# Scan kernel on eight cores: the second channel half walks the state pairs backwards and uses the B and C rows that already lie in the buffers

## The chip, the cores and the metric

The kernel runs on all 8 cores of one Trainium2 chip. Each core computes a quarter of one image's output and needs nothing from the others. The metric is the device time of the slowest core in microseconds. The median of three runs of the kernel before is 1895.12 us (1893.42 to 1897.4).

## The reference, cut to what matters

Two state-space scans (two directions) run over a permuted sequence of 4096 tokens; their outputs are gathered and multiplied by a 1x1 convolution. In the scan, every one of 512 channels has 16 states. B and C are 16 rows each per direction and are the same for all channels:

```
x_dbl = x @ x_proj;  dt, Bs, Cs = split(x_dbl)        # Bs, Cs: (tokens, 16)
delta = softplus(dt @ dt_w + dt_b);  A = -exp(A_log)
for every token t:
    h = h * exp(delta[t] * A) + (delta[t] * x[t]) * Bs[t]    # h: 512 channels x 16 states
    y[t] = sum over the states of h * Cs[t]
out = ((y + x * D) * silu(z)) @ out_proj
```

## The kernel before

The sequence is cut into 8 chunks of T = 512 tokens, for two directions: 16 units. The 512 channels lie as 4 blocks of 128 partitions, in two halves of two blocks. A unit has 16 steps; a step g (0 to 255, s = g mod 16 is its place in the unit) handles one half and one pair of states, so 4 blocks of 128x512 numbers. Steps s = 0 to 7 take the first half with state pairs 0 to 7, steps s = 8 to 15 take the second half with pairs 0 to 7 again.

What a step does, by engine:

- **GpSimd (POOL)**: L1284 multiplies u (delta times x) by the B rows into one of 5 buffers hb, 128x2048 numbers in one instruction; it counts the semaphore bu_ready. I call this product the B product of step g. At the head of step g POOL also multiplies two blocks of step g - 3 by the C rows (L1214, times_c), unless step g - 3 is one of those that VectorE does alone (vector_alone: mostly s = 2, 5, 7, 9, 12, 15). So in steps s = 5, 8, 10, 12, 15 and 2 the POOL has only the B product. At some steps it also issues indirect gathers, and twice in a unit it makes the next u (L1223, after the steps s = 2 and s = 12).
- **ScalarE (ACT)**: exp(delta * A) into PSUM (L1144), and in between most small work. **VectorE (DVE)**: 4 scans (L1349), and the C product of the other two or all four blocks (L1355). **TensorE (PE)**: transposes and sums of the results into PSUM (L824), projections.
- **SyncE (SP)** issues nearly all transfers, in the order of its program. A load of rows for one step is 512 KB: two rows of bc_scr in HBM, sent to 128 partitions. B has 2 buffers (B_RING), C has 4 (C_RING). Before step g's B row is issued (L676), SP waits until the B product of step g - 2 is done, since that frees the buffer. Before step g's C row (L686), it waits until the C products of step g - 4 are done on POOL and DVE.

SP's loop over g has this order: load_b(g), load_c(g - 1), then the permutation matrix pieces that fall due at g (L613, 512 KB each, up to two at a step), token stores (L621, s = 3, 7, 11, 15), store_y (L626, 512 KB of results to HBM, at s = 7 and s = 15), a load of x at s = 12. The wait in load_b is thereby also what paces all these: they follow the B product of step g - 2.

Of the kernel before, what the change touches and what calls it, by code (L numbers as in the profile page):

```python
# [12 lines left out]
P = 128  # L13
# [4 lines left out]
DIN, DS, DTR, TAPS = 512, 16, 16, 4  # L18
T = 512
NCH = L // T  # L20
# [5 lines left out]
UNITS = DIRS * NCH  # L26
# [45 lines left out]
def vector_alone(n):  # L72

    if n == 0:
        return (1, 3, FIRST_SILU_AFTER, 9, 12, 15)
    return (2, SILU_AFTER, 9, 12, 15) if n in (GATHER_UNITS, NCH - 1) else (2, SILU_AFTER, 7, 9, 12, 15)


def vector_blocks(g):
    n, s = divmod(g, STEPS_PER_UNIT)  # L80
    return BLOCKS if s in vector_alone(n) else BLOCKS - 2


def find_steps():
# [416 lines left out]
def scan_phase(nc, t, lay, y_ps, da_ps, g_ps, xt_scr, xn_scr, y_scr, bc_scr, rows, perm, perm_set, out_st, again_out, all_sems, again):  # L501
# [13 lines left out]
    u, y_tok, proj, state = lay.u, lay.y_tok, lay.proj, lay.state  # L515
# [56 lines left out]

    def state_of(g, b):
        n, s = divmod(g, STEPS_PER_UNIT)
        half, pair = divmod(s, PAIRS)
        return state[n // NCH], 2 * pair + b // 2, KH * half + b % 2

    def rows_done(i):

# [38 lines left out]
    def sync_program(sp):  # L618
# [45 lines left out]
        else:  # L664
            weights.load_x(sp, t, 0)
            weights.load_projections(sp, t, 0)
            for b in range(2):
                sp.dma_start(x_in[b], xt_scr[b].rearrange("p (k n) -> p k n", k=KD)).then_inc(x_ld[b], 16)
        def load_b(g):
            n, s = divmod(g, STEPS_PER_UNIT)  # L670
            first = 2 * (s % PAIRS)
            if s == 0:
                sp.wait_ge(bc_out, 16 * (n + 1))
            if g >= B_RING:
                sp.wait_ge(bu_ready, g - B_RING + 1)
            sp.dma_start(b_bc[g % B_RING], bc_scr[n, first:first + 2].rearrange("(o s) t -> o (s t)", o=1).to_broadcast([P, 2 * T])  # L676
                         ).then_inc(b_ld[g % B_RING], 16)

        def load_c(g):
            n, s = divmod(g, STEPS_PER_UNIT)  # L680
            first = DS + 2 * (s % PAIRS)
            if g >= C_RING:
                if pool_times_c(g - C_RING):
                    sp.wait_ge(hc_pool, pool_times_c(g - C_RING))
                sp.wait_ge(hc_vector, vector_times_c(g - C_RING, BLOCKS))
            sp.dma_start(c_bc[g % C_RING], bc_scr[n, first:first + 2].rearrange("(o s) t -> o (s t)", o=1)  # L686
                         .to_broadcast([P, 2 * T])).then_inc(c_ld[g % C_RING], 16)


        for g in range(UNITS * STEPS_PER_UNIT):  # L690
            load_b(g)
            if g:
                load_c(g - 1)
            if not again:
                for j in RELOAD_AT.get(g, ()):
                    load_piece(sp, j)
                if g == 2:
                    for i in range(TC, EARLY_TILES):
                        store_x(i)
# [506 lines left out]
    def gpsimd_program(pool):  # L1206
        def times_c(g):
            first = vector_blocks(g)
            if first == BLOCKS:
                return  # L1210
            h = hb[g % RING][:, first:]
            pool.wait_ge(saved, saves(g))
            pool.wait_ge(c_ld[g % C_RING], 16 * (g // C_RING + 1))
            nc.gpsimd.tensor_tensor(h, h, c_bc[g % C_RING][:, T:].unsqueeze(1).to_broadcast([P, BLOCKS - first, T]),  # L1214
                                    ALU.mult).then_inc(hc_pool, 1)

        def times_step(n, half):
# [54 lines left out]
        for n in range(UNITS):  # L1272
            for s in range(STEPS_PER_UNIT):
                g = n * STEPS_PER_UNIT + s
                half = s // PAIRS
                if g >= C_LAG:
                    times_c(g - C_LAG)
                pool.wait_ge(u_ready, HALVES * n + half + 1)
                pool.wait_ge(b_ld[g % B_RING], 16 * (g // B_RING + 1))
                if g >= RING:  # L1280
                    pool.wait_ge(summed, g - RING + 1)
                both = u[:, KH * half:KH * (half + 1)].unsqueeze(1).to_broadcast([P, 2, KH, T])
                rows_b = b_bc[g % B_RING].rearrange("p (s t) -> p s t", s=2).unsqueeze(2).to_broadcast([P, 2, KH, T])
                nc.gpsimd.tensor_tensor(hb[g % RING].rearrange("p (s k) t -> p s k t", s=2), both, rows_b,  # L1284
                                        ALU.mult).then_inc(bu_ready, 1)
                if s == 2:
                    times_step(n, 1)
                if n + 1 < UNITS and s == 12:
                    times_step(n + 1, 0)
                if not again:  # L1290
                    if g in Z_ROWS_AT:
                        gather_z(Z_ROWS_AT[g])
                    if g in Y_ROWS_AT:
                        gather_y(Y_ROWS_AT[g])
                    if g in GATE_AT:
                        gate(GATE_AT[g])
                    for i in range(EARLY_TILES, NEYE):
                        if FIND_AT[i] + GATHER_LATER == g:
                            if i < NT:
                                gather_x(i)  # L1300
                            gather_value(i)
                    if GATHER_UNITS * STEPS_PER_UNIT <= g < GATHER_UNITS * STEPS_PER_UNIT + EARLY_TILES:
                        gather_value(g - GATHER_UNITS * STEPS_PER_UNIT)
                    if n == FLAG_UNIT and s == 2:
                        pool.wait_ge(value_got, 16 * NEYE)
                        nc.gpsimd.tensor_scalar(lay.hit, lay.vals, 1.0, None, ALU.is_equal).then_inc(hit_ready, 1)
                    if n == FLAG_UNIT and s == 10:
# [16 lines left out]
    def vector_program(dve):  # L1324
# [25 lines left out]
                                         ALU.mult, ALU.add).then_inc(scanned, 1)  # L1350

        def times_c(g, b):
            dve.wait_ge(c_ld[g % C_RING], 16 * (g // C_RING + 1))
            dve.wait_ge(scanned, BLOCKS * g + b + 1)
            nc.vector.tensor_tensor(hb[g % RING][:, b], da_ps[:, b], c_bc[g % C_RING][:, b // 2 * T:(b // 2 + 1) * T],  # L1355
                                    ALU.mult).then_inc(hc_vector, 1)

        nc.vector.memset(x_pre[:, :, 0:PAD], 0.0).then_inc(pad_clear, 1)
# [239 lines left out]
```

## Time and profile before

| | |
|---|---|
| median of 3 runs | 1895.12 us |
| profiled execution | 1890.03 us |
| its span, slowest core (core 4) | 1888.2 us |
| spans of the eight cores | 1875.5 to 1888.2 us |
| POOL busy | 1728.5 us, 92% |
| DVE busy | 1703.3 us, 90% |
| ACT busy | 1425.8 us, 76% |
| PE busy | 1340.5 us, 71% |
| moved by DMA | 463.19 MB, mean 245 GB/s |

The span runs from the first to the last instruction. The profiled execution lasted 1.8 us longer than its span. "Busy" is the union of an engine's instructions; a wait is the idle time just ahead of an instruction, and what ended it is inferred from semaphores.

### The profile page before, as it was taken

The numbers are of one execution on the slowest core, as the hardware profiler recorded it, in microseconds if no ns is written. First come the engines' busy times: TensorE is split into PE (matmuls) and PEld (weight loads), VectorE is DVE, ScalarE is ACT, GpSimd is POOL, SyncE is SP. The second block draws the span as 40 slices with busy tenths as digits, with TensorE's granted clock in tenths as the row PEclk, the third lists the DMA queues.
The fourth block names the chain that finished last, engine by engine and source line by source line (L and its number), as shares of the span: only waits on it lengthen the run. The fifth ranks groups of instructions, "written<-read, shape, count | busy, mean of one in ns | idle before, by whom it ended". The sixth has DMA issues, their size and how long they took to land.

```text
span 1888.2 us, 24674 instructions; the slowest of 8 cores (1875.5 to 1888.2 us)
## 1 busy us (share of the span) xinstructions
PE 1340.5 (71%) x7554; PEld 933.8 (49%) x7554; DVE 1703.3 (90%) x1883; ACT 1425.8 (76%) x2998; POOL 1728.5 (92%) x577
## 2 busy tenths in 40 slices
PE   1767786868678585856868686777768776776575
PEld 1335455546455454535555554545455554545354
DVE  0079899999999999999999999999999999999994
ACT  3478787777778787787878878887887878887653
POOL 0089999999999999999999999999999999999994
PEclk9978887978788697877869887888979887887888
DMA  8968888898898888779887878988888889887552
GB/s 253 301 218 265 274 252 259 247 253 230 273 274 231 258 252 248 257 218 280 254 250 237 250 248 259 272 243 269 240 265 250 257 247 264 266 240 228 168 183 80
DMA packets 149885, 463.19 MB, mean 245 GB/s; under 512 B 19920, under 2 KB 41680, under 8 KB 149744
## 3 DMA queue, kind: packets, MB, share of 16 engines
q1 hardware_dynamic: 141072, 444.59, 79.0%
q0 software_dynamic: 5120, 10.52, 1.8%
q10 hardware_dynamic: 3552, 6.42, 1.0%
q8 instruction: 62, 1.02, 0.2%
q14 instruction: 79, 0.65, 0.1%
HBM read 434.20 MB, written 27.26 MB: 244 GB/s over the span
## 4 chain that ended last, share of the span: by engine, by line
POOL 40%; DMA 40%; issue 8%; DVE 4%; PE 4%; ACT 2%; SPq 1%; POOLq 0%; ACTq 0%; DVEq 0%
DMA arena<-bc_scr 38%; POOL arena L1284 33%; POOL arena L1214 4%; PE g_ps L800 2%; DVE da_ps L1349 1%; DVE arena L1349 1%; DMA arena<-spiral_dram 1%; POOL arena L1260 1%; DVE arena L1355 1%; SPq L601 1%; POOL arena L1223 1%; PE g_ps L790 1%; PE y_ps L824 0%; DMA arena<-x_tok_dram,rows 0%; PE y_ps L879 0%
## 5 line engine op out<-in xcount | busy, mean ns | idle before, releaser
L1284 POOL TENSOR_TENSOR arena<-arena 128x2048 f32<-128x2048 f32 x256 | 1158.7, 4533 | 20.0 <-issue 14.7
L1349 DVE TENSOR_TENSOR_SCAN da_ps<-da_ps,arena 128x512 f32<-128x512 f32 x700 | 860.4, 1273 | 57.2 <-POOL arena L1284 37.5
L1144 ACT ACTIVATE da_ps<-arena 128x512 f32<-128x512 f32 x1024 | 685.0, 684 | 17.1 <-ACT arena L956 0.4
L824 PE MATMUL y_ps<-arena 128*128 128x128 f32 x4096 | 597.2, 310 | 73.3 <-POOL arena L1214 72.2
L824 PEld LDWEIGHTS y_ps<-arena 128*128 128x128 f32 x4096 | 555.9, 163 | 174.9 <-POOL arena L1214 79.6
L1355 DVE TENSOR_TENSOR arena<-da_ps,arena 128x512 f32<-128x512 f32 x700 | 443.8, 676 | 2.0 <-DMA arena<-bc_scr 1.8
L1349 DVE TENSOR_TENSOR_SCAN arena<-da_ps,arena 128x512 f32<-128x512 f32 x324 | 396.8, 1266 | 1.0 <-ACT da_ps L1144 1.0
L1214 POOL TENSOR_TENSOR arena<-arena 128x1024 f32<-128x1024 f32 x162 | 382.0, 2358 | 1.1 <-ACT arena L1021 0.5
L1014 ACT ACTIVATE arena<-da_ps 128x2 f32<-128x2 f32 x350 | 58.8, 168 | 265.3 <-DVE arena L1355 256.8
L800 PE MATMUL g_ps<-arena 128*128 128x512 f32 x512 | 231.8, 595 | 9.0 <-ACT arena L939 7.4
L991 ACT ACTIVATE arena<-arena 128x1024 f32<-128x1024 f32 x192 | 200.6, 1045 | 0.0
L790 PE MATMUL g_ps<-arena 128*128 128x512 f32 x256 | 131.3, 660 | 26.8 <-ACT arena L939 23.3
L742 PE MATMUL g_ps<-arena 128*128 128x2 bf16 x1536 | 50.9, 166 | 138.2 <-issue 98.9
L811 PE MATMUL g_ps<-arena 16*128 16x512 f32 x128 | 97.8, 893 | 69.8 <-ACT arena L956 64.2
L800 PEld LDWEIGHTS g_ps<-arena 128*128 128x128 f32 x512 | 92.0, 189 | 105.7 <-issue 93.2
L838 PE MATMUL y_ps<-arena 128*128 128x128 f32 x512 | 83.4, 327 | 60.8 <-ACT arena L1036 60.8
L742 PEld LDWEIGHTS g_ps<-arena 128*128 128x128 bf16 x1536 | 48.9, 104 | 150.5 <-issue 126.0
L838 PEld LDWEIGHTS y_ps<-arena 128*128 128x128 f32 x512 | 77.7, 235 | 70.2 <-issue 65.4
L806 PE MATMUL g_ps<-arena 128*48 128x512 f32 x128 | 91.9, 886 | 27.4 <-issue 27.4
L1255 POOL DMA_INDIRECT arena<-x_tok_dram,rows x32 | 31.6, 987 | 77.9 <-ACT arena L920 74.3
L790 PEld LDWEIGHTS g_ps<-arena 128*128 128x128 f32 x256 | 52.9, 219 | 85.7 <-issue 56.8
L1223 POOL TENSOR_TENSOR arena<-arena 128x1024 f32<-128x1024 f32 x32 | 75.5, 2360 | 17.6 <-DVE arena L1328 17.6
(97 smaller groups left out, 1001.0 us busy)
## 6 DMA issues: line engine op xcount, KB each, us to landing
arena<-bc_scr SPq DMA_DIRECT2D x512, 512.0 KB, 6.8
arena<-spiral_dram SPq DMA_DIRECT2D x216, 512.0 KB, 9.3
arena<-despiral_dram SPq DMA_DIRECT2D x64, 512.0 KB, 8.1
y_scr<-arena SPq DMA_DIRECT2D x32, 512.0 KB, 9.3
xt_scr<-arena ACTq DMA_DIRECT2D x8, 512.0 KB, 7.4
xn_scr<-arena SPq DMA_DIRECT2D x32, 128.0 KB, 9.0
arena<-xt_scr SPq DMA_DIRECT2D x8, 512.0 KB, 8.9
arena<-in_proj_dram SPq DMA_DIRECT2D x2, 512.0 KB, 20.2
```

The costliest lines, as they stand in the source:

```text
L742: m = nc.tensor.matmul(bank[:, 0:2], high, lay.places_bf[:, b], start=(b == 0), stop=(b == NT - 1))
L790: m = nc.tensor.matmul(bank, lay.w_in[:, k, col:col + P], moving, start=(k == 0), stop=(k == KD - 1))
L800: m = nc.tensor.matmul(bank, lay.conv_diag[:, j, a], x_pre[:, j, a:a + T], start=(a == 0), stop=(a == TAPS - 1))
L811: m = nc.tensor.matmul(bank, lay.w_dt[W:W + DTR, j * P:(j + 1) * P], proj[W:W + DTR], start=True, stop=True)
L824: m = nc.tensor.matmul(sums_at(q, b % KH), hb[g % RING][:, b, q * P:(q + 1) * P], ident, is_transpose=True, start=False, stop=last, skip_g ...
L838: m = nc.tensor.matmul(sums_at(q, k), xs[n % 2][:, at, q * P:(q + 1) * P], lay.skip_diag[n // NCH][:, at], start=(k == 0 and q % 2 == 0), ...
L991: nc.scalar.activation(piece, piece, ACT.Exp, scale=-3e38, accum_out=lay.zeros[:, p.cell:p.cell + 1]).then_inc(counted, 1)
L1144: nc.scalar.activation(da_ps[:, b], delta(n, k), ACT.Exp, scale=a_neg[n // NCH][:, k, st:st + 1]).then_inc(da_ready, 1)
L1214: nc.gpsimd.tensor_tensor(h, h, c_bc[g % C_RING][:, T:].unsqueeze(1).to_broadcast([P, BLOCKS - first, T]), ALU.mult).then_inc(hc_pool, 1)
L1284: nc.gpsimd.tensor_tensor(hb[g % RING].rearrange("p (s k) t -> p s k t", s=2), both, rows_b, ALU.mult).then_inc(bu_ready, 1)
L1349: nc.vector.tensor_tensor_scan(h, da_ps[:, b], hb[g % RING][:, b], where[:, st, k:k + 1], ALU.mult, ALU.add).then_inc(scanned, 1)
L1355: nc.vector.tensor_tensor(hb[g % RING][:, b], da_ps[:, b], c_bc[g % C_RING][:, b // 2 * T:(b // 2 + 1) * T], ALU.mult).then_inc(hc_vector, 1)
```

## The change

The order of the pairs in the second half is turned round: steps s = 8 to 15 take pairs 7 to 0. So the last rows of the first half are the first of the second. B rows of steps s = 8 and 9 and C rows of steps s = 8 to 11 are not loaded: they lie in the buffers still. Buffers are chosen by functions (b_slot, c_slot) in place of g mod 2 and g mod 4, and each wait for a landing counts the loads of its buffer so far. In the steps without a B row, SP waits for the B product of step g - 2 all the same and issues nothing. In SP's loop load_c(g - 1) stands ahead of load_b(g).

```
+def pair_of(s):
+    return s if s < PAIRS else STEPS_PER_UNIT - 1 - s
+def b_slot(g):
+    n, s = divmod(g, STEPS_PER_UNIT)
+    return (pair_of(s) + n) % B_RING
+def c_slot(g):
+    n, s = divmod(g, STEPS_PER_UNIT)
+    slot = pair_of(s) % C_RING
+    return slot if n % 2 == 0 else C_RING - 1 - slot
+def loads_b(g):
+    return not PAIRS <= g % STEPS_PER_UNIT < PAIRS + B_RING
+def loads_c(g):
+    return not PAIRS <= g % STEPS_PER_UNIT < PAIRS + C_RING
...
         def load_b(g):
+            if not loads_b(g):
+                sp.wait_ge(bu_ready, g - B_RING + 1)
+                return
             n, s = divmod(g, STEPS_PER_UNIT)
-            first = 2 * (s % PAIRS)
+            first = 2 * pair_of(s)
...
         def load_c(g):
+            if not loads_c(g):
+                return
...
         for g in range(UNITS * STEPS_PER_UNIT):
-            load_b(g)
             if g:
                 load_c(g - 1)
+            load_b(g)
...
-                pool.wait_ge(b_ld[g % B_RING], 16 * (g // B_RING + 1))
+                pool.wait_ge(b_ld[b_slot(g)], 16 * B_LOADS[g])
...
-            dve.wait_ge(c_ld[g % C_RING], 16 * (g // C_RING + 1))
+            dve.wait_ge(c_ld[c_slot(g)], 16 * C_LOADS[g])
```

B_LOADS and C_LOADS are lists: how many loads of step g's buffer there have been up to g.

## Rows read from the trace of the kernel before

**Rows 1.** The page: busy times of the engines; the chain's shares by engine and line.
```profile
PE 1340.5 (71%) x7554; PEld 933.8 (49%) x7554; DVE 1703.3 (90%) x1883; ACT 1425.8 (76%) x2998; POOL 1728.5 (92%) x577
...
POOL 40%; DMA 40%; issue 8%; DVE 4%; PE 4%; ACT 2%; SPq 1%; POOLq 0%; ACTq 0%; DVEq 0%
DMA arena<-bc_scr 38%; POOL arena L1284 33%; POOL arena L1214 4%; PE g_ps L800 2%; DVE da_ps L1349 1%; DVE arena L1349 1%; DMA arena<-spiral_dram 1%; POOL arena L1260 1%; DVE arena L1355 1%; SPq L601 1%; POOL arena L1223 1%; PE g_ps L790 1%; PE y_ps L824 0%; DMA arena<-x_tok_dram,rows 0%; PE y_ps L879 0%
```

**Rows 2.** Groups, core 4: busy us, mean ns | idle before, releasers.
```profile
L1284 POOL TENSOR_TENSOR arena<-arena 128x2048 f32<-128x2048 f32 x256 | 1158.7, 4533 | 20.0 <-issue 14.7 <-DMA arena<-bc_scr 2.6 <-PE y_ps L824 1.5
L1349 DVE TENSOR_TENSOR_SCAN da_ps<-da_ps,arena 128x512 f32<-128x512 f32 x700 | 860.4, 1273 | 57.2 <-POOL arena L1284 37.5 <-ACT da_ps L1144 19.1 <-issue 0.3
...
L1214 POOL TENSOR_TENSOR arena<-arena 128x1024 f32<-128x1024 f32 x162 | 382.0, 2358 | 1.1 <-ACT arena L1021 0.5
```

**Rows 3.** DMA: queue (packets, MB, share); issues of rows (KB, us to landing).
```profile
q1 hardware_dynamic: 141072, 444.59, 79.0%
...
arena<-bc_scr SPq DMA_DIRECT2D x512, 512.0 KB, 6.8
```

**Rows 4.** Timeline of POOL, core 4, unit 4, steps 7 and 8.
```profile
596.02 2.34 POOL L1214 TENSOR_TENSOR arena<-arena 128x1024 f32<-128x1024 f32 x1
598.33 4.53 POOL L1284 TENSOR_TENSOR arena<-arena 128x2048 f32<-128x2048 f32 x1
603.77 4.51 POOL L1284 TENSOR_TENSOR arena<-arena 128x2048 f32<-128x2048 f32 x1 [0.91 <-issue]
```

**Rows 5.** Timeline of SP, core 4, the issues ahead of step 8.
```profile
589.33 0.79 SPq L626 DMA_DIRECT2D y_scr<-arena  x1
596.08 0.32 SPq L676 DMA_DIRECT2D arena<-bc_scr  x1
```

**Rows 6.** Issue to landing, core 4: L676 (B), L686 (C), L626 (y_scr).
```profile
DMA to landing us min/median/max: 3.6/6.2/11.4
...
DMA to landing us min/median/max: 4.5/7.3/12.3
...
DMA to landing us min/median/max: 3.0/8.6/12.8
```

**Rows 7.** Waits of POOL, core 4: us in total, times, longest.
```profile
POOL arena L1284 <- issue: 14.7, 15, 1.9
...
POOL arena L1284 <- DMA arena<-bc_scr: 2.6, 1, 2.6
```

**Rows 8.** Timeline of POOL, core 4: first and last wait at step 8.
```profile
271.05 4.51 POOL L1284 TENSOR_TENSOR arena<-arena 128x2048 f32<-128x2048 f32 x1 [1.26 <-issue]
...
1682.06 4.52 POOL L1284 TENSOR_TENSOR arena<-arena 128x2048 f32<-128x2048 f32 x1 [1.32 <-issue]
```

**Rows 9.** Waits of POOL, core 7 (two rows) and core 3.
```profile
POOL arena L1284 <- issue: 16.4, 18, 1.8
...
POOL arena L1284 <- DMA arena<-bc_scr: 3.4, 3, 1.5
...
POOL arena L1284 <- issue: 17.1, 19, 2.1
```

**Rows 10.** Timeline of POOL, core 7: waits at steps 8, 11 and 0.
```profile
156.47 9.05 POOL L1284 TENSOR_TENSOR arena<-arena 128x2048 f32<-128x2048 f32 x2 [0.86 <-issue]
...
178.39 9.03 POOL L1284 TENSOR_TENSOR arena<-arena 128x2048 f32<-128x2048 f32 x2 [1.34 <-DMA arena<-bc_scr]
...
1097.57 4.54 POOL L1284 TENSOR_TENSOR arena<-arena 128x2048 f32<-128x2048 f32 x1 [1.37 <-issue]
```

**Rows 11.** Spans and granted clock by core.
```profile
core 3: 1887.3 us, clock 0.825
core 4: 1888.2 us, clock 0.830
...
core 6: 1883.3 us, clock 0.823
core 7: 1887.0 us, clock 0.824
```

More of the change, by code:

```diff
@@ L81, in vector_blocks, with loads_so_far @@
     return BLOCKS if s in vector_alone(n) else BLOCKS - 2
+def pair_of(s):
[11 more added lines that the diff above has]
+    return not PAIRS <= g % STEPS_PER_UNIT < PAIRS + C_RING
+def loads_so_far(loads, slot):
+    so_far, seen = [], {}
+    for g in range(UNITS * STEPS_PER_UNIT):
+        if loads(g):
+            seen[slot(g)] = seen.get(slot(g), 0) + 1
+        so_far.append(seen[slot(g)])
+    return so_far
+B_LOADS, C_LOADS = loads_so_far(loads_b, b_slot), loads_so_far(loads_c, c_slot)
 def find_steps():
@@ L574, in state_of @@
         n, s = divmod(g, STEPS_PER_UNIT)
-        half, pair = divmod(s, PAIRS)
-        return state[n // NCH], 2 * pair + b // 2, KH * half + b % 2
+        return state[n // NCH], 2 * pair_of(s) + b // 2, KH * (s // PAIRS) + b % 2
     def rows_done(i):
@@ L675, in load_b @@
                 sp.wait_ge(bu_ready, g - B_RING + 1)
-            sp.dma_start(b_bc[g % B_RING], bc_scr[n, first:first + 2].rearrange("(o s) t -> o (s t)", o=1).to_broadcast([P, 2 * T])
-                         ).then_inc(b_ld[g % B_RING], 16)
+            sp.dma_start(b_bc[b_slot(g)], bc_scr[n, first:first + 2].rearrange("(o s) t -> o (s t)", o=1).to_broadcast([P, 2 * T])
+                         ).then_inc(b_ld[b_slot(g)], 16)
         def load_c(g):
+            if not loads_c(g):
+                return
             n, s = divmod(g, STEPS_PER_UNIT)
-            first = DS + 2 * (s % PAIRS)
+            first = DS + 2 * pair_of(s)
             if g >= C_RING:
@@ L685, in load_c @@
                 sp.wait_ge(hc_vector, vector_times_c(g - C_RING, BLOCKS))
-            sp.dma_start(c_bc[g % C_RING], bc_scr[n, first:first + 2].rearrange("(o s) t -> o (s t)", o=1)
-                         .to_broadcast([P, 2 * T])).then_inc(c_ld[g % C_RING], 16)
+            sp.dma_start(c_bc[c_slot(g)], bc_scr[n, first:first + 2].rearrange("(o s) t -> o (s t)", o=1)
+                         .to_broadcast([P, 2 * T])).then_inc(c_ld[c_slot(g)], 16)
         for g in range(UNITS * STEPS_PER_UNIT):
-            load_b(g)
             if g:
                 load_c(g - 1)
+            load_b(g)
             if not again:
@@ L1212, in times_c @@
             pool.wait_ge(saved, saves(g))
-            pool.wait_ge(c_ld[g % C_RING], 16 * (g // C_RING + 1))
-            nc.gpsimd.tensor_tensor(h, h, c_bc[g % C_RING][:, T:].unsqueeze(1).to_broadcast([P, BLOCKS - first, T]),
+            pool.wait_ge(c_ld[c_slot(g)], 16 * C_LOADS[g])
+            nc.gpsimd.tensor_tensor(h, h, c_bc[c_slot(g)][:, T:].unsqueeze(1).to_broadcast([P, BLOCKS - first, T]),
                                     ALU.mult).then_inc(hc_pool, 1)
@@ L1282, in gpsimd_program @@
                 both = u[:, KH * half:KH * (half + 1)].unsqueeze(1).to_broadcast([P, 2, KH, T])
-                rows_b = b_bc[g % B_RING].rearrange("p (s t) -> p s t", s=2).unsqueeze(2).to_broadcast([P, 2, KH, T])
+                rows_b = b_bc[b_slot(g)].rearrange("p (s t) -> p s t", s=2).unsqueeze(2).to_broadcast([P, 2, KH, T])
                 nc.gpsimd.tensor_tensor(hb[g % RING].rearrange("p (s k) t -> p s k t", s=2), both, rows_b,
@@ L1352, in times_c @@
         def times_c(g, b):
-            dve.wait_ge(c_ld[g % C_RING], 16 * (g // C_RING + 1))
+            dve.wait_ge(c_ld[c_slot(g)], 16 * C_LOADS[g])
             dve.wait_ge(scanned, BLOCKS * g + b + 1)
-            nc.vector.tensor_tensor(hb[g % RING][:, b], da_ps[:, b], c_bc[g % C_RING][:, b // 2 * T:(b // 2 + 1) * T],
+            nc.vector.tensor_tensor(hb[g % RING][:, b], da_ps[:, b], c_bc[c_slot(g)][:, b // 2 * T:(b // 2 + 1) * T],
                                     ALU.mult).then_inc(hc_vector, 1)
```

## The prediction

> **What bounds the kernel now.** I read the busy times first, then the chain, then the groups, then the waits of the busiest engine, then its timeline beside SP's. POOL is busy 1728.5 us of 1888.2 and DVE 1703.3 [rows 1]. The chain gives POOL 40% and DMA another 40%, nearly all of it rows of bc_scr [rows 1]. Read alone, this says that half of the kernel waits for rows. The groups say otherwise: the 256 B products (1158.7 us) had only 20.0 us of idle time ahead of them, and the 162 C products of POOL 1.1 us [rows 2]. The chain steps back through a row's landing whenever that was the last event ahead of a POOL instruction, even where POOL was still busy with the one before it. So POOL's own work is the bound, at a fixed 4.53 and 2.36 us apiece. DVE is close behind, and it waits for POOL: 37.5 us of its idle time ahead of the scans was ended by L1284, 19.1 by ACT [rows 2].
>
> What can be won is POOL's waiting time. On core 4 it is 14.7 us in 15 waits "issue" and 2.6 us in one put down to the row [rows 7]. "Issue" is a landing too: in [rows 4] the B product of step 8 in unit 4 could have started at 602.86 and started at 603.77, and its row had been issued at 596.08 [rows 5], 7.7 us earlier, where the median row takes 6.2 us to land [rows 6]. The row of a step is issued at the end of the B product two steps back, so its time window is two POOL steps less one product. At step 8, where POOL has no C product, that is 2.34 + 4.53 = 6.8 us. Steps 0, 5, 12 and 15 have the same narrow window. A median of 6.2 against 6.8 is enough on average and too little where something slow stands in the queue. Ahead of step 8's row stands the store of y, issued at 589.33 [rows 5], and stores of y take 8.6 us [rows 6]. The same store stands ahead of step 0's row. On core 4 twelve of the waits are at step 8 and sum to 12.9 us, from 1.26 us in unit 1 to 1.32 us in unit 14 [rows 8].
>
> The slowest core sets the time, and cores 3 and 7 are within 1.2 us of core 4 [rows 11]. Core 7's waits are 16.4 + 3.4 = 19.8 us, and core 3's 17.1 and a little [rows 9]; theirs are spread differently. I sorted core 7's by step: step 8 has 5 (4.3 us), steps 10 and 11 have 5 (4.6 us), step 0 has 9 (7.3 us); [rows 10] show one of each kind. Core 3 is like it: 6.7 us at step 8, 3.5 us at step 11.
>
> **The change part by part.**
>
> *B rows of steps 8 and 9 not loaded.* The B product of step 8 finds its row in the buffer, landed since step 7. Its waits go entirely: 12.9 us on core 4, 4.3 on core 7, 6.7 on core 3. Nothing else is late there: POOL's other operands have held it 1.5 us in the whole run (the PE wait in [rows 2]). Step 9 waited nowhere, so nothing is gained there.
>
> *Less traffic in steps 8 to 11.* Per unit 2 of 16 B rows and 4 of 16 C rows are gone, 96 of 512 in all. The queue of SP was busy 79.0% of the span for 444.59 MB [rows 3]; 0.524 MB of that is 1.76 us of all its engines. The row of step 11 had two rows and up to two matrix pieces ahead of it within the same window; now at most one row and the pieces. A wait of 1.3 us [rows 10] is smaller than one transfer's 1.76 us. I expect most of the waits at steps 9 to 12 to go: from 0 (these rows were late for a reason outside the queue, such as the other cores' reads) to 4.6 us on core 7, 3.5 on core 3, 0.5 on core 4. I take half for the sum, since the timeline doesn't say what delayed each of them.
>
> *Order, C ahead of B.* C of step g - 1 waits for the C products of step g - 5. POOL does these at the head of step g - 2, so 4.53 us before the B product g - 2 ends and B of step g may be issued; DVE's are earlier still. So the C row leaves SP 4.5 to 7 us earlier than before, right behind the stores or 2.4 us after the last B row, and then SP waits for the B row's turn as before. B rows are issued at the same points. Of what is queued behind load_c: load_b(g), then pieces and stores of step g. They are held only if the C wait ended later than the B wait, which this order of POOL's products excludes. What C gains: DVE's C products waited 1.8 us for rows in the whole run, on an engine that waits for POOL anyway: nothing in the time. What B may lose: between two B issues there was always one C row in the queue and there still is one, only another step's. At the narrow steps it is issued 4.53 us ahead of the B row, and by 1.76 us a transfer it is mostly out of the way. Bounds: 0 us a row, to the full difference of C's and B's landing, 7.3 - 6.2 = 1.1 us [rows 6]. I take 0, as the row of the same queue with a C in it lands at 6.2 today; 1.1 is the second rival.
>
> *SP pacing itself without a row.* The wait in steps 8 and 9 is for the same count as before, so pieces and stores go out at the same points. No instruction is added on another engine. The waits for landings are the same in number. Cost 0; both ends are 0, since SP had been waiting at this place for POOL in any case.
>
> *The turned order of pairs* leaves each step's instructions, shapes and dependences as they are (the state that a step continues is the one of the same step a unit before). Cost 0.
>
> **The sum.** With the waits of step 8 gone core 7 ends at 1887.0 - 4.3 = 1882.7 us, core 3 at 1880.6, core 4 at 1875.3; core 6, at 1883.3 [rows 11], needs to lose only 0.6 us of its own, and the four cores not listed are shorter than 1882.7 already and lose waits too. The slowest is then 1882.7, 5.5 less than 1888.2. With half of those at 10 and 11 it is 1882.7 - 2.3 = 1880.4; with all, 1878.1, a gain of 10.1. I take 1880.4, rounded to a gain of 8 us. Core 4's own 13 us don't count: they make another core the slowest. DVE had 57.2 us of idle time ahead of its scans, so it doesn't become the bound for 8 us. The profiled execution lasted 1890.0 us and the median is 1895.1, 5.1 more; the gain is taken off the median: 1887.
>
> **The rivals.**
>
> 1. *All rows land sooner.* With less traffic in the whole unit, also the waits at 0, 5 and 15 go. Then each core loses all its waits: core 4 1888.2 - 17.3 = 1870.9, core 7 1867.2. Gain 17.3 us, 1878. [...] Against it: steps 0 and 15 lie 4 to 8 steps behind the lighter stretch and see the same queue as before. The Trainium skill (DMA: Bandwidth & Descriptors, Latency and other measured facts) says that a lighter load on HBM makes the fixed part of a transfer smaller; by that rule this rival would be the likelier. Here the shortest B row took 3.6 us and the median 6.2 [rows 6], so there is room for it.
>
> 2. *C in front makes B late (slower).* The mechanism: at the narrow steps 0, 2, 5, 12 and 15, whose window is 6.8 us, a C row stands in the queue ahead of the B row where it stood behind it. If it costs B the 1.1 us, the median row lands at 7.3, 0.5 us late, at 5 steps of 16 units: 40 us, less the 8 won: 32 us slower, 1927. Half of that is 12 us slower, 1907. It decides from the point where the queue is still at work on the C row 4.53 us after its issue; C rows land 7.3 us after issue today. The Trainium skill (the same page, Queues, rings and completion order) says that on each DMA engine a ring's descriptors are taken in the order of issue, which speaks for it. Against it: the count of transfers between two B rows is unchanged, and the 79% share of the queue [rows 3] leaves it gaps.
>
> 3. *The waits come back elsewhere (no change).* The slowest core keeps its step 0 waits (7.3 us on core 7), the B row of step 10 becomes the first late one after the store of y, or a core gets by chance what core 4 had. Then 0 to 3.8 us are won: 1893. For it: the waits move from core to core, 4.3 us at step 8 on one and 12.9 on another. Against it: step 10's window has a C product and two B products, 9.1 us or more, and only pieces in front.
>
> 4. *The chain is right*, and rows are 38% of the span: 96/512 of that is 0.19 x 0.38 x 1888 = 134 us, 1761. Only 17 us of waiting [rows 7] contradict it.
>
> **How the numbers follow.** The forecast (gain 5.5 to 10 us) has 0.48, rival 1 has 0.15, rival 2 0.10, rival 3 0.25, rival 4 0.02. About 0.2% (3.8 us) is what a measurement tells from no change. Faster: 0.48 + 0.15 + 0.02 = 0.65; same 0.25; slower 0.10. The range leaves out rivals 2 and 4 (0.12) and reaches to the two others: 1878 to 1895. The forecast's own range is 1885 to 1890.
>
> **What would show it.** Right: no wait ahead of L1284 at steps 8 to 10; POOL's waits for rows down from 17 to 20 us to about 5 to 12 on each core; L676 issues 224, L686 192, median landing of C unchanged or shorter; POOL's busy time the same. Wrong: waits of about 0.5 us or more at many steps 0, 5, 12 and 15, and B's median landing above 6.8 us (rival 2); SP waiting long at L686 for DVE or POOL with B issued later than the product two steps back; or the same sum of waits, only at other steps (rival 3). If POOL's busy time or 4.53 us a product changed, the bound was not what I took it for.

## The result and the profile after

The changed kernel takes 1900.13 us (median of 20 runs, 1890.44 to 1923.49) beside 1894.66 us for the kernel before (20 runs). The ratio is 1.0039 [1.0023, 1.0054]: slower by 0.39%, some 7.4 us, where 8 us less were forecast. The profiled execution has a span of 1903.2 us on core 1.

The page of the changed kernel: span, busy times, SP's queue (packets, MB, share of time), the chain's shares by engine and the transfers of rows.

```profile
span 1903.2 us, 24540 instructions; the slowest of 8 cores (1875.4 to 1903.2 us)
PE 1365.4 (72%) x7554; PEld 949.9 (50%) x7554; DVE 1703.7 (90%) x1883; ACT 1426.1 (75%) x2998; POOL 1728.9 (91%) x577
q1 hardware_dynamic: 127248, 394.25, 69.2%
POOL 45%; DMA 30%; issue 12%; DVE 5%; PE 4%; ACT 3%; SPq 1%; POOLq 0%; ACTq 0%; DVEq 0%
arena<-bc_scr SPq DMA_DIRECT2D x416, 512.0 KB
```

POOL and DVE are busy as long as before [rows 1]. The queue's share fell from 79.0% to 69.2% [rows 3]. So the change did what it says, and the time still rose. The groups of core 1, busy us and mean ns, then idle us ahead of them and what ended it:

```profile
L1326 POOL TENSOR_TENSOR arena<-arena 128x2048 f32<-128x2048 f32 x256 | 1158.5, 4534 | 37.5 <-issue 31.1 <-DMA arena<-bc_scr 4.3 <-PE y_ps L866 1.3
L1391 DVE TENSOR_TENSOR_SCAN da_ps<-da_ps,arena 128x512 f32<-128x512 f32 x700 | 860.6, 1273 | 74.5 <-POOL arena L1326 50.9 <-ACT da_ps L1186 22.9
```

These answer to the rows of L1284 and L1349 in [rows 2]: the product takes the same time, its idle time is 37.5 us where it was 20.0, and DVE waits longer for it. The timeline of POOL on core 1 (start us, us, instruction, idle before) at the end of unit 0 and at step 8 of unit 4:

```profile
199.71 4.52 POOL L1326 TENSOR_TENSOR arena<-arena 128x2048 f32<-128x2048 f32 x1
...
206.62 4.55 POOL L1326 TENSOR_TENSOR arena<-arena 128x2048 f32<-128x2048 f32 x1
211.12 2.36 POOL L1256 TENSOR_TENSOR arena<-arena 128x1024 f32<-128x1024 f32 x1
217.72 4.53 POOL L1326 TENSOR_TENSOR arena<-arena 128x2048 f32<-128x2048 f32 x1 [4.24 <-issue]
...
603.37 2.36 POOL L1256 TENSOR_TENSOR arena<-arena 128x1024 f32<-128x1024 f32 x1
605.67 9.00 POOL L1326 TENSOR_TENSOR arena<-arena 128x2048 f32<-128x2048 f32 x2
```

The last line is the products of steps 7 and 8 of unit 4 without a gap; before, 0.91 us was lost there [rows 4]. The line with 4.24 is step 0 of unit 1: it waited 4.24 us. Its row in SP's timeline of the same core:

```profile
197.46 0.32 SPq L716 DMA_DIRECT2D arena<-bc_scr  x1
...
200.71 1.34 SPq L663 DMA_DIRECT2D y_scr<-arena  x1
202.15 1.07 SPq L728 DMA_DIRECT2D arena<-bc_scr  x1
204.31 0.32 SPq L716 DMA_DIRECT2D arena<-bc_scr  x1
204.68 0.66 SPq L650 DMA_DIRECT2D arena<-spiral_dram  x1
205.44 0.69 SPq L728 DMA_DIRECT2D arena<-bc_scr  x1
```

B of step 0 was issued at 204.31, right behind the product two steps back (the line of 199.71), as before. The product that needed it began 13.4 us later. The median B row (L716) takes 5.8 us on core 4 (6.2 before [rows 6]), the median C row (L728) 7.7 (7.3 before):

```profile
DMA to landing us min/median/max: 3.3/5.8/11.8
...
DMA to landing us min/median/max: 3.5/7.7/15.5
```

I summed the waits ahead of the B product by step over all 256 steps and eight cores, from the timeline. In us per core:

| kernel | step 0 | step 1 | step 8 | step 10 | step 11 | step 15 | all steps |
|---|---|---|---|---|---|---|---|
| before | 4.2 | 0.2 | 6.5 | 0.5 | 2.5 | 0.8 | 17.0 |
| after | 14.0 | 3.0 | 0.0 | 1.9 | 0.0 | 1.9 | 22.7 |

The steps that were forecast to lose their waits lost them (9 us). Step 0, of which nothing was forecast, took 9.8 us more, and step 1 another 2.8. "All steps" counts the waits for PE too, which are 4.2 us per core after and 0.8 before: those at step 10 and most at step 15 are of this kind. For rows alone the sums are some 16 us per core before and 18 after. So the mean moved little, but the slowest core sets the time, and the waits for rows are now spread unevenly: 35.5 us on core 1 and 8.6 on core 3, where no core had more than 19.8 before. These waits are for the row itself: 43 of the 102 have a landing on record, and in all 43 the product began within 0.3 us of it, mostly 0.12 us after. The question is why the rows of step 0 are late, when they are issued at the same point into a queue with less in it.

### The profile page after: what moved, and what is told of

Read it like the earlier page. It is cut to its first block, busy times and chain, and to the rows that moved or that the text cites. A ratio compares the mean times of both kernels' runs of the same rounds, so it can differ in the third digit from the quotient of the medians.

```text
span 1903.2 us, 24540 instructions; the slowest of 8 cores (1875.4 to 1903.2 us)
## 1 busy us (share of the span) xinstructions
PE 1365.4 (72%) x7554; PEld 949.9 (50%) x7554; DVE 1703.7 (90%) x1883; ACT 1426.1 (75%) x2998; POOL 1728.9 (91%) x577
## 3 DMA queue, kind: packets, MB, share of 16 engines
q1 hardware_dynamic: 127248, 394.25, 69.2%
## 4 chain that ended last, share of the span: by engine, by line
POOL 45%; DMA 30%; issue 12%; DVE 5%; PE 4%; ACT 3%; SPq 1%; POOLq 0%; ACTq 0%; DVEq 0%
POOL arena L1326 35%; DMA arena<-bc_scr 28%; POOL arena L1256 6%; DVE arena L1391 2%; DVE da_ps L1391 2%; DVE arena L1397 1%; DMA arena<-spiral_dram 1%; POOL arena L1302 1%; SPq L638 1%; PE g_ps L842 1%; ACT da_ps L1186 1%; POOL arena L1265 1%; PE g_ps L853 1%; PE y_ps L866 1%; PE g_ps L832 0%
## 5 line engine op out<-in xcount | busy, mean ns | idle before, releaser
L1326 POOL TENSOR_TENSOR arena<-arena 128x2048 f32<-128x2048 f32 x256 | 1158.5, 4534 | 37.5 <-issue 31.1
L866 PE MATMUL y_ps<-arena 128*128 128x128 f32 x4096 | 601.8, 312 | 76.1 <-POOL arena L1256 74.4
L866 PEld LDWEIGHTS y_ps<-arena 128*128 128x128 f32 x4096 | 560.6, 163 | 178.6 <-POOL arena L1256 81.2
L842 PE MATMUL g_ps<-arena 128*128 128x512 f32 x512 | 238.2, 609 | 8.7 <-ACT arena L981 5.7
L832 PE MATMUL g_ps<-arena 128*128 128x512 f32 x256 | 138.1, 689 | 26.7 <-ACT arena L981 22.5
L842 PEld LDWEIGHTS g_ps<-arena 128*128 128x128 f32 x512 | 94.0, 193 | 108.7 <-issue 96.2
L880 PE MATMUL y_ps<-arena 128*128 128x128 f32 x512 | 86.9, 336 | 55.5 <-ACT arena L1078 55.5
L880 PEld LDWEIGHTS y_ps<-arena 128*128 128x128 f32 x512 | 81.1, 244 | 65.3 <-issue 61.1
L848 PE MATMUL g_ps<-arena 128*48 128x512 f32 x128 | 87.9, 851 | 24.4 <-issue 24.3
L832 PEld LDWEIGHTS g_ps<-arena 128*128 128x128 f32 x256 | 55.1, 227 | 90.0 <-issue 62.6
## 6 DMA issues: line engine op xcount, KB each, us to landing
arena<-spiral_dram SPq DMA_DIRECT2D x216, 512.0 KB, 13.6
arena<-in_proj_dram SPq DMA_DIRECT2D x2, 512.0 KB, 18.3
```

Source lines behind the costliest of these rows:

```text
L832: m = nc.tensor.matmul(bank, lay.w_in[:, k, col:col + P], moving, start=(k == 0), stop=(k == KD - 1))
L842: m = nc.tensor.matmul(bank, lay.conv_diag[:, j, a], x_pre[:, j, a:a + T], start=(a == 0), stop=(a == TAPS - 1))
L866: m = nc.tensor.matmul(sums_at(q, b % KH), hb[g % RING][:, b, q * P:(q + 1) * P], ident, is_transpose=True, start=False, stop=last, skip_g ...
L880: m = nc.tensor.matmul(sums_at(q, k), xs[n % 2][:, at, q * P:(q + 1) * P], lay.skip_diag[n // NCH][:, at], start=(k == 0 and q % 2 == 0), ...
```

## The experiments

Each ratio is to the kernel before, in the same call. "Step 0: 5.9" is the mean wait per core ahead of the B product of step 0, as in the table, from one profiled execution of each kernel. "All steps" includes waits for PE, which differ from run to run (9.7 us of 21.2 in e5, 6.2 of 14.8 in e4, 9.7 of 18.3 in e14, 1.5 of 4.4 in e9).

### The parts alone: order, rows left out, direction

Three theories stood first. The order theory: C ahead of B makes B late. The load theory: with rows left out in one half the queue's load is uneven, and that costs at step 0. The address theory: the backward walk reads rows that get in each other's way. (Their letters in the expectations are O, L and A, and D for the later form of A.)

**e1**, the kernel before with the order alone:

```
-            load_b(g)
             load_c(g - 1)
+            load_b(g)
```

> The kernel before with load_c(g - 1) ahead of load_b(g) in SP's loop and nothing else changed; all 512 rows are loaded. Theory O (order): in the changed kernel the row of step 0 is late because the C row of step 15 now stands behind the store of y and ahead of it; then this kernel has the step 0 waits of the changed one (14 us a core, against 4.2 before) and step 8, which also follows a store of y, has as much: 10 to 25 us slower than before. Theory L (uneven load): the order is harmless, and it is the missing rows of steps 8 to 11 that let the transfers bunch up later; then this kernel is within 3 us of the one before and its step 0 waits stay near 4 us.

Measured 0.9946 [0.9925, 0.9968], 1880.55 us. Step 0: 0.3, step 8: 1.5, step 11: 0.0.

```profile
L1284 POOL TENSOR_TENSOR arena<-arena 128x2048 f32<-128x2048 f32 x256 | 1158.7, 4534 | 24.6 <-PE y_ps L824 19.5 <-issue 4.0 <-DMA arena<-bc_scr 0.3
```

Most of the idle time in this row (core 2) is for PE, which is told of at the end. For rows it has 4.3 us, before 17.3 on core 4 [rows 2]; over the eight cores the means are 4.3 and some 16. So the order makes the kernel faster, by some 10 us, and the order theory is out. The load theory, which had this kernel within 3 us of the one before, didn't have the gain either. SP's timeline shows what it changed. The kernel before (core 4) issues the C row (L686) 0.42 us after the B row (L676):

```profile
212.65 0.32 SPq L676 DMA_DIRECT2D arena<-bc_scr  x1
213.07 0.38 SPq L686 DMA_DIRECT2D arena<-bc_scr  x1
```

In e1 the C row mostly goes 2.3 us after one B row and 4.5 us ahead of the next (core 4):

```profile
214.08 0.32 SPq L676 DMA_DIRECT2D arena<-bc_scr  x1
216.38 0.32 SPq L686 DMA_DIRECT2D arena<-bc_scr  x1
220.86 0.32 SPq L676 DMA_DIRECT2D arena<-bc_scr  x1
```

**e2**, the changed kernel with B ahead of C again: the rest of the change.

> The changed kernel with load_b(g) ahead of load_c(g - 1) again; the backward walk and the 96 rows saved stay. Theory O: no waits at steps 8 to 11, step 0 back at about 4 us a core (7 at most): 5 to 10 us faster than before. Theory L: step 0 waits stay near 14 us and step 1 near 3 us, and the time is that of the changed kernel, 4 to 8 us slower than before.

Measured 1.0045 [1.0019, 1.0072], 1906.58 us; step 0: 13.0, step 8: 0.0, all steps 24.2. The loss is in the reuse or the turned walk. Core 6:

```profile
L1326 POOL TENSOR_TENSOR arena<-arena 128x2048 f32<-128x2048 f32 x256 | 1158.6, 4535 | 32.9 <-issue 27.3 <-PE y_ps L866 2.6 <-DMA arena<-bc_scr 1.9
```

**e6** tells these two apart. It leaves out the same loads as e2, in the forward walk, so steps 8 to 11 compute with rows that don't belong to them: its result is wrong, and only its time is of use. The buffers are g mod 2 and g mod 4 again (not shown):

```
 def pair_of(s):
-    return s if s < PAIRS else STEPS_PER_UNIT - 1 - s
+    return s % PAIRS
```

> B ahead of C as in the kernel before; the second half walks forwards as before, but its steps 8, 9 (B) and 8 to 11 (C) load nothing and use whatever rows lie there, so these steps compute with wrong rows. Transfers are those of e2_reuse_only (96 fewer), at the addresses of the kernel before. Theory T (the thinned traffic does it): step 0 waits near 13 us a core and 4 to 10 us slower than before, as e2_reuse_only. Theory A (the order of addresses does it: the backward walk ends on the rows of pair 0, and the next unit begins with pair 0 again, so that four transfers in a row read the same offsets): step 0 waits about 4 us, and with no waits at steps 8 to 11, 5 to 10 us faster than before.

Measured 0.9951 [0.9928, 0.9974], 1884.63 us; step 0: 5.9, step 8: 0.0, all steps 11.4.

```profile
L1323 POOL TENSOR_TENSOR arena<-arena 128x2048 f32<-128x2048 f32 x256 | 1158.1, 4533 | 14.1 <-issue 10.0 <-DMA arena<-bc_scr 1.6 <-PE y_ps L863 1.6
```

That is 9.3 us less than before: the forecast of 8, from the same steps. The load theory falls, as the load is the same as in e2 and step 0 waits 5.9 us, not 13.

**e7** is the reverse: the kernel before, with pairs backward and every row loaded.

```
-        return state[n // NCH], 2 * pair + b // 2, KH * half + b % 2
+        return state[n // NCH], 2 * pair_of(s) + b // 2, KH * (s // PAIRS) + b % 2
...
-            first = 2 * (s % PAIRS)
+            first = 2 * pair_of(s)
```

> The kernel before with the second half backwards and every row loaded, B ahead of C: the addresses of e2_reuse_only, the traffic of the kernel before. Theory A: step 0 waits near 13 us a core, 8 to 15 us slower than before. Theory T: step 0 waits near 4 us and the time that of the kernel before within 4 us.

Measured 1.0096 [1.0061, 1.013], 1910.59 us; step 0: 8.3, step 8: 8.3, step 12: 3.2, all steps 26.7.

```profile
L1288 POOL TENSOR_TENSOR arena<-arena 128x2048 f32<-128x2048 f32 x256 | 1159.0, 4535 | 40.7 <-issue 37.2 <-DMA arena<-bc_scr 1.2 <-PE y_ps L828 0.8
```

The turned walk alone costs 0.96%, some 18 us, with every row loaded and no wait, instruction or order of issue touched. Only the addresses differ, those of the rows and of the states that go with them. The expectation named the direction rightly and missed the sizes: it had 8 to 15 us and 13 us at step 0. Step 0 has 4 us more than before; steps 8 (6.5 before) and 12 (0.1 before) have most of the rest, and the 3.2 us at step 12 aren't explained.

### The store of y ahead of step 0

**e3, e4, e5, e8** move the store of y in front of step 0's row two steps forward: in the changed kernel, in e2, in the kernel before and in e1.

```
-STORE_Y_LOW, STORE_Y_HIGH, LOAD_X = 15, 7, 12
+STORE_Y_LOW, STORE_Y_HIGH, LOAD_X = 13, 7, 12
```

> The changed kernel with the store of y of the first half issued at step 13 in place of 15, so that what follows it is the row of step 14, which has the widest window. Theory O in its full form (store of y, then C, then B): the step 0 waits fall from 14 us to under 5 us and the kernel is 5 to 12 us faster than before. If the C row alone, without the store, delays B: step 0 waits fall by less than half. Theory L: the waits move to steps 14 to 0 and their sum stays above 18 us a core.

> B ahead of C, 96 rows saved, and the store of y of the first half at step 13. Theory O: like e2_reuse_only, with the remaining step 0 waits gone as well: 9 to 14 us faster than before, the fastest of the four. Theory L: no better than e3_after_y13, still 10 us or more of waits a core around the end of a unit.

> The kernel before with the store of y of the first half at step 13 in place of 15 and nothing else. If that store is what makes the row of step 0 late, its 4.2 us of waits a core fall under 1.5 and the kernel is 2 to 5 us faster. If it isn't, they stay and the time is the same.

> The kernel before with C ahead of B and the store of y of the first half at step 13; all rows loaded. e1_order_only left almost no wait at step 0 (0.3 us a core), so the moved store has nothing to win there: within 3 us of e1_order_only, about 10 us faster than before. If the store also holds up what is not seen as a wait at step 0, up to 5 us more.

| kernel | ratio | median us | step 0 | all steps |
|---|---|---|---|---|
| e3 | 0.998 [0.9957, 1.0002] | 1890.68 | 5.6 | 11.8 |
| e4 | 0.9983 [0.9958, 1.0007] | 1891.17 | 3.1 | 14.8 |
| e5 | 0.9983 [0.9957, 1.001] | 1890.77 | 0.7 | 21.2 |
| e8 | 0.9927 [0.9901, 0.9952] | 1878.64 | 0.5 | 5.8 |

With the store away the changed kernel has 5.6 us at step 0 instead of 14.0, so the store has a part in it. It isn't the whole: e3 keeps 13.6 and 8.5 us there on cores 6 and 7, and the same store stood ahead of step 0 before. In time e3, e4 and e5 win only 3 to 4 us, with intervals that reach 1, where e3 and e4 were expected to win 5 or more.

### The addresses

In bc_scr a row pair is 4 KB. In a unit, B's pair p lies at 4p KB and C's at 32 + 4p, and the next unit begins at 64. The backward walk ends a unit on pair 0 and begins the next with pair 0. So the four transfers of rows around the edge, with stores and matrix pieces between them, read at 0 (B of step 15), 32 (C of 15), 64 (B of step 0) and 96 KB (C of 0): all equal modulo 32 KB. In the forward walk B goes from 28 to 64.

**e9** puts two unused rows behind each unit, which makes the step from unit to unit 68 KB, and changes nothing else. **e10** is e9 with the store of y at 13.

```
-        bc_scr = nc.dram_tensor("bc_scr", (UNITS, W, T), F32).ap()
+        bc_scr = nc.dram_tensor("bc_scr", (UNITS, W + 2, T), F32).ap()
...
-                act.dma_start(bc_scr[n], proj[0:W]).then_inc(bc_out, 16)
+                act.dma_start(bc_scr[n, 0:W], proj[0:W]).then_inc(bc_out, 16)
```

> The changed kernel with two unused rows (4 KB) behind each unit's 32 rows of bc_scr, so that a unit's rows begin 68 KB behind the last one's and not 64 KB; rows within a unit stay where they are. Theory D (distance): a B and a C transfer in flight at once slow each other where their rows lie 32 KB apart; in the changed kernel C of step 15 (pair 0 of unit n) and B of step 0 (pair 0 of unit n + 1) do. The pad makes it 36 KB: step 0 waits fall from 14 us a core to 7 or less and the kernel is 5 to 10 us faster than before. Theory S (sequence): what hurts is something else in the backward walk, such as descending addresses or four transfers of pair 0 in a row: no effect, 5 to 9 us slower than before.

> The changed kernel with the pad and the store of y of the first half at step 13. Theory D: nearly no waits left (under 4 us a core), 12 to 16 us faster than before, level with e8_order_y13 or a little better. Theory S: like e3_after_y13, 2 to 6 us faster than before.

Measured: e9 0.9924 [0.9906, 0.9942], 1879.19 us; step 0: 1.2, all steps 4.4. e10 0.9912 [0.9897, 0.9927], 1875.97 us; step 0: 0.2. Beside the changed kernel e9 is 0.9924 / 1.0039 = 0.9885, 22 us less (both ratios to the kernel before, from different calls).

```profile
L1326 POOL TENSOR_TENSOR arena<-arena 128x2048 f32<-128x2048 f32 x256 | 1157.6, 4531 | 7.6 <-DMA arena<-bc_scr 3.3 <-issue 2.3 <-PE y_ps L866 1.2
```

SP and POOL of e9 at the same place (core 7), start us and us:

```profile
203.47 0.32 SPq L716 DMA_DIRECT2D arena<-bc_scr  x1
...
205.78 4.54 POOL L1326 TENSOR_TENSOR arena<-arena 128x2048 f32<-128x2048 f32 x1
210.28 2.35 POOL L1256 TENSOR_TENSOR arena<-arena 128x1024 f32<-128x1024 f32 x1
212.59 4.53 POOL L1326 TENSOR_TENSOR arena<-arena 128x2048 f32<-128x2048 f32 x1
```

The row was issued at 203.47, and the product began at 212.59 without waiting: it landed within 9.1 us, where 13.4 passed above. The Trainium skill (DMA: Bandwidth & Descriptors, Latency and other measured facts) tells of copies between HBM tensors whose rows lie a large power of two apart: at 4 MiB they run at about half rate, and 4 KiB of padding restores it; it calls channel aliasing an inference. The smallest distance in that row, 512 KiB, runs at nearly the full rate. By its kind that rule agrees with e9, where 4 KB also cured it; its figures don't carry over, as the distances here are 32 to 128 KB and the loss was there.

**e11** is e7 with the same two rows of padding.

> e7_backward_all (all rows loaded, B ahead of C) with the pad. Two places there have B and C rows 32 KB apart in flight together: step 0 (over the unit's edge) and step 8 (B and C both of pair 7, within a unit); both had 8.3 us of waits a core. The pad mends the first alone. Theory D: step 0 waits back to 4 us, step 8 still near 8 us, 4 to 6 us faster than e7_backward_all. Theory S: both stay and the time too, 14 to 22 us slower than before.

Measured 1.0065 [1.0041, 1.0088], 1904.07 us; step 0: 2.1 (8.3 in e7), step 8: 14.5.

```profile
L1288 POOL TENSOR_TENSOR arena<-arena 128x2048 f32<-128x2048 f32 x256 | 1158.9, 4534 | 30.3 <-issue 24.8 <-PE y_ps L828 2.8 <-DMA arena<-bc_scr 1.4
```

The padding cures step 0 alone. At steps 7 and 8 e7 and e11 read the same two rows of HBM twice in succession, and B and C of pair 7 lie 32 KB apart there; no padding between units parts either. In e11 step 8 has 14.5 us, against 6.5 in the kernel before, and the ratio is still 1.0065. In e7 it has 8.3, little above before, so the size of this isn't known, and which of the two makes it wasn't tried. The changed kernel doesn't load B there.

**e14** is e2 (B ahead of C) with the padding, for the worth of the order where no rows collide.

> The changed kernel with the pad, and B ahead of C as in the kernel before. It has the transfers of e6_skip_forward with the right rows: step 0 waits 4 to 7 us, none at steps 8 to 11, 5 to 11 us faster than before, and 3 to 6 us slower than e9_after_pad, which has C ahead. If the order is worth nothing once the edge is mended, it is level with e9_after_pad, within 2 us.

Measured 0.9963 [0.9941, 0.9986], 1887.61 us; step 0: 3.2. e9 has 0.9924: the order is worth 0.4% here, and 0.5% in e1. With the collision it was worth nothing that can be measured (1.0039 against 1.0045). e14 is also the forecast itself with the right rows and without the collision: some 7 us less than before.

**Which rows collide?** The first form of the address theory (D) named C of step 15, which lies 32 KB from B of step 0. **e13** stores C's pairs two places on (pair p at 32 + 4 ((p - 2) mod 8) KB), which parts C from B and leaves B of step 15 and B of step 0 at 64 KB. **e12** makes the kernel before have 32 KB between the B and C rows issued together at every step (C from 36 KB on, a unit of 72).

```
-            first = DS + 2 * pair_of(s)
+            first = DS + 2 * ((pair_of(s) - 2) % PAIRS)
```

> The kernel before, walking forwards, with its C rows moved 4 KB back in a unit of 36 rows, so that at every step the B row of pair p and the C row of pair p - 1, issued one right behind the other, lie exactly 32 KB apart (28 KB in the kernel before). ScalarE writes the rows of a unit in two transfers in place of one, 16 transfers of 32 KB more in all. Theory D: waits for rows at nearly all the narrow steps 0, 5, 8, 12 and 15, B's landing above 7 us, and 15 to 60 us slower than before. Theory S: the time of the kernel before within 4 us.

> The changed kernel with no pad; within the unit's 16 C rows the pairs are stored two places further on (pair p in the place of pair p - 2, pairs 0 and 1 last), so C of step 15 (pair 0) lies 56 KB into its unit and 8 KB ahead of the next unit's B of step 0; the B rows of steps 15 and 0 stay 64 KB apart. No two rows that are issued next to each other are 32 KB apart. ScalarE writes a unit's rows in three transfers in place of one. Theory D32 (the 32 KB between C and B did it): step 0 waits from 14 us a core to 5 or less, 6 to 14 us faster than before, like e9_after_pad. Theory D64 (the 64 KB between the B rows did it): step 0 waits stay above 10 us and it is 4 to 9 us slower than before.

Measured: e12 1.0101 [1.0058, 1.0143], 1918.78 us; step 0: 9.6, step 5: 1.7, step 8: 14.3, step 12: 1.8, step 15: 2.0, all 33.9. e13 1.0143 [1.0112, 1.0173], 1918.47 us; step 0: 38.3, all 46.1.

```profile
L1286 POOL TENSOR_TENSOR arena<-arena 128x2048 f32<-128x2048 f32 x256 | 1158.5, 4533 | 55.7 <-issue 41.8 <-DMA arena<-bc_scr 10.6 <-PE y_ps L825 2.2
```

```profile
L1328 POOL TENSOR_TENSOR arena<-arena 128x2048 f32<-128x2048 f32 x256 | 1158.1, 4533 | 51.3 <-issue 48.6 <-PE y_ps L866 2.0
```

e13 is against the theory as I had put it: with C parted from B, step 0 is slower by far, and by more than the second case of its expectation (26 us over before, expected 4 to 9). What is left at one residue is B of step 15 with B of step 0 (0 and 64), and C of the same steps (56 and 120). So D became: rows of a unit's last step and the next one's first whose distance is a multiple of 32 KB, B with B and C with C. e12 has the loss, but mainly at steps 0 and 8, which have a store of y ahead, and little at 5, 12 and 15, where I had expected as much. At its edge B goes from 28 to 72 KB, 44 KB apart, so D in its new form doesn't explain its 9.6 us at step 0.

**e15** and **e16** set the step between units in the changed kernel to 96 and 128 KB (W + 16 and W + 32 rows). **e17** is e13 with two rows of padding. **e18** has C of step g - 1 64 KB behind B of step g, which is issued with it, else as e12.

> The changed kernel with 16 unused rows behind each unit: B rows of steps 15 and 0 lie 96 KB apart (64 before the pad), C of step 15 and B of step 0 lie 64 KB apart. If only rows exactly 64 KB apart that are in flight together hurt, whichever they are, step 0 waits stay above 8 us a core through the second pair. If it takes B against B (or C against C) at 64 KB, they fall to 5 us or less and it is 5 to 14 us faster than before. If any distance that is a multiple of 32 KB hurts, they stay as they were, 14 us.

> The changed kernel with 32 unused rows behind each unit: B of step 15 to B of step 0 is 128 KB, C to C 128 KB, C of step 15 to B of step 0 96 KB. If multiples of 64 KB hurt: step 0 waits of 10 us a core or more and 3 to 10 us slower than before. If 64 KB alone hurts: waits of 5 us or less, 5 to 14 us faster than before.

> e13_c_rotated with two unused rows behind each unit: same rotation, same three writes of rows, but no two rows of the same kind 64 KB apart. If the 64 KB made e13's 38 us of waits at step 0: 5 us or less, and 8 to 15 us faster than before. If the rotation or the writes made them: they stay above 20 us and it is 15 us slower or more.

> e12_c_32k_behind_b with the C rows 32 KB further back, so that at every step the B row and the C row issued right behind it lie 64 KB apart. If rows 64 KB apart that are in flight together slow each other: clearly slower than e12 (26 us over before), 40 us or more over before, with waits at all narrow steps. If not: the time of the kernel before within 8 us.

e15 1.0089 [1.0054, 1.0124], e16 1.0091 [1.0055, 1.0127], e17 0.9913 [0.9876, 0.9951]. e18 gave no interval. Its five runs scatter from 1917.53 to 1973.16 us; the two shortest, 1917.53 and 1924.28, are 19 and 26 us above the 1898.17 of the kernel before (e12: 26). The profiled one (1924.28) has 29.3 us at all steps, with 12.3 at step 8 and 5.5 at step 0. It is slower than before, but neither case of its expectation (40 us or more, 8 or less) is shown.

```profile
L1326 POOL TENSOR_TENSOR arena<-arena 128x2048 f32<-128x2048 f32 x256 | 1158.6, 4534 | 47.7 <-issue 42.9 <-DMA arena<-bc_scr 3.7 <-POOL arena L1326 0.2
```

```profile
L1328 POOL TENSOR_TENSOR arena<-arena 128x2048 f32<-128x2048 f32 x256 | 1158.2, 4533 | 13.2 <-issue 8.2 <-DMA arena<-bc_scr 3.6 <-PE y_ps L866 0.4
```

The first row is e15 (core 1), the second e17 (core 1). So padding as such doesn't help; 32 or 64 KB of it leaves the waits where they were, and 4 KB takes them away. e17 takes 43 us from e13 by 4 KB. It also writes the rows in three transfers where the others write one, so that this isn't what slowed e13, and hardly what slowed e12 and e18, which write them in two. The kernels by what their rows at the unit's end and the next one's start have between them:

| B of step 15 to B of step 0 | kernels | step 0, us per core |
|---|---|---|
| 36 KB (forward) | before, e1, e6 | 4.2, 0.3, 5.9 |
| 68 KB | e9, e11, e14, e17 | 1.2, 2.1, 3.2, 1.5 |
| 64 KB | after, e2, e7, e13 | 14.0, 13.0, 8.3, 38.3 |
| 96 KB | e15 | 17.0 |
| 128 KB | e16 | 15.6 |

e12 (44 KB, 9.6 us) and e18 (76 KB, 5.5 us) aren't in it: in them every B row is issued with a C row that lies 32 or 64 KB from it. The kernels with the store of y at 13 are left out too.

The transfers' own time shows it in e13. e13 and e17 move the same 394.25 MB, and SP's queue was busy 74.0% of the span in e13 and 70.5% in e17. The row of e13, then that of e17:

```profile
q1 hardware_dynamic: 127248, 394.25, 74.0%
```

```profile
q1 hardware_dynamic: 127248, 394.25, 70.5%
```

Between the changed kernel (69.2%) and e9 (68.7%) this share differs little.

## Why the prediction was wrong

The steps in its order:

- **What bounds the kernel**: held. POOL's busy time (1728 to 1730 us) and its 4.53 us a product are unchanged in every kernel, and the time follows POOL's waits: e13 with 46.1 us of them is the slowest of those that load fewer rows, and e9 and e10 with 4.4 and 4.5 us are among the fastest. Rival 4 is out.
- **B rows of steps 8 and 9**, and **less traffic in steps 8 to 11**: held. Step 8 went from 6.5 to 0.0 us per core and step 11 from 2.5 to 0.0. In e6 the two are worth 9.3 us, in e14 7, forecast 8. One reading under it was off: the 8.6 us in [rows 6] are those of all transfers of y_scr, and the stores alone (L626) take 9.3.
- **Order, C ahead of B, "I take 0"**: mis-sized, and with the wrong sign in its bounds, which were 0 to 1.1 us more a row. Alone it makes the kernel 10 us faster (e1), with padding 7 us faster (e9 against e14), with the collision nothing. The rows of B and C used to leave SP 0.42 us apart; now a C row mostly leaves 2.3 us after one B row and 4.5 us ahead of the next. That this is why they land sooner is argued and wasn't tried by itself. Rival 2, which had the order as a loss of 12 to 32 us, is wrong: e1 waits 0.3 us at step 0.
- **SP pacing, cost 0**: nothing contradicts it. B of step 0 is issued right behind the product two steps back.
- **The turned order of pairs "leaves each step's instructions, shapes and dependences as they are", "Cost 0"**. This is the step that failed. It counted what each transfer is, and not which addresses are read together. e2 against e6 is 1.0045 / 0.9951, 18 us for the direction alone; e9 against the changed kernel, where each unit's rows begin 4 KB further from the last one's, is 22 us. In the sum: 9 won at steps 8 to 11, some 18 lost by the direction, and an order that brings 7 to 10 only where nothing collides.
- **Rival 1** (all rows land sooner) didn't come: the median B row on core 4 went from 6.2 to 5.8 us only, the median C row from 7.3 to 7.7, and step 0 waited longer.
- **Rival 3** (the waits come back elsewhere, no change) had the place right, step 0, but held that it would keep what it had. It more than tripled, by a cause that none of the cases had. Hence the time lies above the range, whose upper end of 1895 was a case of no change; the only case of a loss stood beyond it.

What was to show it: no wait at step 8 (held), 224 and 192 loads (held, 416 in all), median landing of C no longer (missed: 7.7 us, 7.3 before), waits for rows down to 5 to 12 us a core (missed: 8.6 to 35.5, over 12 on five of the eight). In e9, where the collision is gone, they are 0.2 to 5.6, and the gain is 14 us, more than was forecast, as the order adds to it.

The best version is e10: the change, the two rows of padding and the store of y at step 13, 1875.97 us (1874.98 to 1878.38), 0.9912 [0.9897, 0.9927]. Over the changed kernel the padding does nearly all of it; e9 and e10 can't be told apart. But the parts don't add up. e8, which loads all 512 rows, walks forwards and has only the order and the store of y moved, has 0.9927 [0.9901, 0.9952], and e1 with the order alone 0.9946. The intervals of e8 and e10 overlap, so what the 96 rows saved are still worth beside the order isn't shown.

**What stays open.** Which part of the memory the rows of equal residue share isn't shown, and 32 KB is only the largest distance that divides the slow ones of the table (64, 96 and 128): steps of 8 and 16 KB between units weren't tried. e12, with 44 KB at the edge, waits 9.6 us there all the same. Nor is it a rule that every such pair is slow. In e1 each C row reads 32 KB behind the B row issued 2.3 us ahead of it, at every step, and e1 is fast; in e12 they leave 0.4 us apart, and it is slow at steps 0 and 8, each of which has a store of y ahead. How many rows of one residue it takes, how close together, and what part the store has, isn't settled, nor why e13 waits 38 us where the changed kernel waits 14.

## What to carry to other kernels

When the order of loads changes, write down the addresses of those that are in flight together, across the end of the loop too: a turned walk puts equal rows of neighbouring units side by side. If they lie a multiple of a power of two apart, a few KB of padding in the scratch tensor is the cheap test, as it changes nothing else. And of a bundle of edits that comes out slower, measure each one alone: here two were gains, 10 us for the order and 7 to 9 for the rows left out (14 together), hidden by the third.

## What the runs showed of the hardware that I had not expected

- Transfers of 512 KB that read row pairs at a multiple of 32 KB from each other land late at the end of a unit: 8 to 38 us of waits over 15 places, against 1 to 3 us with 4 KB of padding. Such a distance doesn't always cost: e1 has it between B and C of each step and waits 0.3 us at step 0.
- C ahead of B in SP's order, by which a C row leaves 2.3 us after the B row and not 0.42 us, is worth 0.4 to 0.5% (e1, e9 against e14).
- In some profiled executions the cores of one die were granted a lower clock, and POOL then waited for PE, in e1 at steps 9, 10 and 15. The cores of e1, one of each die:

```profile
core 2: 1899.8 us, clock 0.732
...
core 7: 1874.1 us, clock 0.816
```

On core 2 the PE waits are 19.5 us of 24.6, as the row of e1 above shows. They say nothing of the order of the loads; that is why e1 is judged by its ratio and by its waits for rows.
